# Gates computed in pairs at a chunk's end, experts' base in two banks, first columns of the scan inputs all at once

## The chip, the cores and the metric

The kernel runs on one core of a Trainium2 chip. The metric is device time in microseconds (us) of one execution: 1579.77 us, the median of 3 runs (1578.48 to 1580.84). The engines are named as the profile names them: PE (TensorE, with PEld for its weight loads), DVE (VectorE), ACT (ScalarE), POOL (GpSimd) and SP (SyncE, which issues DMAs).

## The reference

Two layers over 2048 tokens of width 512. Layer 0 is a block-masked linear layer and a SwiGLU network; the change does not touch it. Layer 1 is a selective state-space block followed by a mixture of LoRA experts:

```
proj = h @ W_in.T;  x, gate = proj[..., :1024], proj[..., 1024:]
x = silu(causal 4-tap convolution of x)
ts, Bm, Cm = rms-normalised parts of x @ W_x.T          # 32, 16 and 16 columns
dt = softplus(ts @ W_dt.T + b_dt);  A = -exp(A_log)
def step(state, inp):                                     # over the 2048 tokens, in order
    dA = exp(dt_t[..., None] * A)                         # 1024 channels x 16 states
    state = state * dA + (dt_t * u_t)[..., None] * B_t[:, None, :]
    y = einsum('bdn,bn->bd', state, C_t)
y = (ys + x * D) * silu(gate);   x = x + ga * (y @ W_out.T)
h = layernorm(x) * (1 + cb) + sb
base = h @ base_W.T;  probs = softmax(h @ router_W.T);  top 2 of 8 experts, weights renormalised
mid = (h @ lora_A) * weight of the expert;   out = x + gb * (base + 2 * mid @ lora_B)
```

## The kernel before

Layer 1 works in 8 chunks of 256 tokens. Channels lie on the 128 partitions in 8 blocks, two groups of 4 (DG). A chunk's scan has 32 **slots** (`STEPS`): slot s treats group s // 16 and state s % 16. In each slot

- POOL forms the scan's input `dbu` = dt·u·B (`db`, L1958: one product of 128x1024) and then adds to two of its columns what the last chunk's state carries in (the **head**, L1962: 128x2, behind a wait for the product). It may be 4 slots ahead of the scan (`AHEAD`);
- ACT forms the decays exp(dt·A) in PSUM (`exps`, L1664, two halves of two ACTIVATEs, each waiting for the half scan before) and saves the last column of the scan before (`keep_state`, L1677, the carry);
- DVE runs the scan along the tokens (`scans`, L2130, two halves of 128x512; two blocks of channels lie one behind the other in one scan, which is why the second block's first column must hold the folded-in old state);
- PE transposes the states of one slot (`turn_h`, L1445, 8 matmuls), and DVE one slot later adds them, weighted by C, to the output (`add_state`, L2143, two of 128x512). For the first 4 states of each group it goes another way: POOL multiplies by C (`weigh_h`, L1980), PE sums in PSUM (`add_h`, L1433), and ACT copies the sum out (`join_acc`, L1821) in slot 5 and 21; only then are PSUM's banks free for the slots' transposes. h has a ring of 4 buffers, so scan s waits until slot s-4 has been read.

Around the scan of chunk i run three more stages, placed into slots by tables: the input stage of the chunk ahead (n = i+1: x tiles, convolution, gates, W_x, rms, dt), and the output stage of the chunk behind (p = i-1: output projection, layer norm, router, experts). All orders are static: each engine executes its own program in the order written, and semaphores hold it where data are missing. Names the text uses:

- `gate_tile(n, m)`, gates m = 0 to 7: 12 matmuls and a bias (L159 to L161, L1359) into a quarter of a bank of ps_m; `gate_tanh` (ACT, L1744, 128x256) and `make_sg` (DVE, L2179, 128x256) follow. `GA_AT` puts gates 0 to 3 in slots 17, 19, 20, 21 of the chunk before, `GB_AT` gates 4 to 7 in slots 0 and 2 of the chunk itself.
- `turn_y`/`make_y` (L1455, L2225) gate and finish two blocks of y; `YB_AT` puts blocks 4 and 6 of the chunk behind in slots 0 and 2. `turn_in_a` (L1307) transposes the new chunk's input, for its first half into ps_s, the bank that `turn_y` uses. DVE's `low` (L2149) takes the rests of it.
- `out_projection(p, q)`, q = 0 to 7 (L1469): q 0 and 1 in slots 30 and 31 (`WO_NEXT`), the others in slots 1 to 7 (`WO_AT`).
- `experts(p, q)`, q = 0 to 3 (`BASE_AT`, slots 22, 27, 28, 29), all in one bank (ps_o): the base product, then the tokens themselves (L1533), then the LoRA part (L1535), then ACT's copy `base_out` (L1807) before the second half may begin. `turn_mid` (slot 26) makes the LoRA part's input.
- `rms_pow` (POOL, L2015 and L2017) and `rms_apply` (DVE, L2192, L2195) normalise B, C and ts in slots 21 to 23; `dt_log`/`dt_add` (ACT L1768, POOL L2025) finish dt, `dt_u` (L2061) gives dt·u, `first_decay` and `fold_carry` (ACT L1671, POOL L1970) give the columns that the heads add.
- `inv_std_a` (POOL, L1997 to L2003) and `normalise` (ACT, L1702) make the layer norm of the chunk that comes in.

## Time and profile before

| | |
|---|---|
| median of 3 runs | 1579.77 us |
| profiled execution | 1580.56 us |
| span from its first to its last instruction | 1578.8 us, granted TensorE clock 0.954 |
| busy: PE, PEld | 1382.6 us (88%), 991.9 us (63%) |
| busy: DVE | 1260.6 us (80%) |
| busy: ACT | 911.6 us (58%) |
| busy: POOL | 1079.1 us (68%) |

The shares are means over two layers of different kind. Layer 0 and layer 1's start end at some 536 us of the span, where DVE's first scan begins; from there on 8 chunks follow. The rows below are of layer 1. In a timeline a row has the start, the duration, the engine, the line and the operation; `x2` joins two instructions of a kind, and a bracket gives idle time before the row and what ended it.

### The profile page before, as it was taken

The numbers are of one execution on the slowest core, as the hardware profiler recorded it, in microseconds if no ns is written. First come the engines' busy times: TensorE is split into PE (matmuls) and PEld (weight loads), VectorE is DVE, ScalarE is ACT, GpSimd is POOL, SyncE is SP. The second block draws the span as 40 slices with busy tenths as digits, with TensorE's granted clock in tenths as the row PEclk, the third lists the DMA queues.
The fourth block names the chain that finished last, engine by engine and source line by source line (L and its number), as shares of the span: only waits on it lengthen the run. The fifth ranks groups of instructions, "written<-read, shape, count | busy, mean of one in ns | idle before, by whom it ended". The sixth has DMA issues, their size and how long they took to land.

```text
span 1578.8 us, 25232 instructions
## 1 busy us (share of the span) xinstructions
PE 1382.6 (88%) x8773; PEld 991.9 (63%) x8773; DVE 1260.6 (80%) x1693; ACT 911.6 (58%) x2416; POOL 1079.1 (68%) x957
## 2 busy tenths in 40 slices
PE   6789999999999688699899799899899979978677
PEld 5467677767776466467567557557656746745543
DVE  4684674456434489999999999999999999999993
ACT  3332343324222766777777777687687687775651
POOL 0343243222323598898998998999899899899970
PEclk9699999999999889899999999999999999999588
DMA  9431221200001200200200110110020030020001
...
DMA packets 32389, 77.17 MB, mean 49 GB/s; under 512 B 3667, under 2 KB 4723, under 8 KB 31750
## 3 DMA queue, kind: packets, MB, share of 16 engines
...
## 4 chain that ended last, share of the span: by engine, by line
POOL 27%; PE 14%; DVE 13%; issue 7%; ACT 7%; DVEq 0%; POOLq 0%; ACTq 0%
POOL dbu L1958 15%; DVE h L2130 8%; POOL h L1980 6%; DVE acc L2143 4%; PE ps_o L1469 3%; PE ps_h L1445 3%; ACT ps_a L1664 2%; POOL dbu L1962 1%; PE ps_h L1433 1%; POOL dtu L2061 1%; POOL dt L2025 1%; PE ps_m L1408 1%; PE ps_m L159 1%; PE ps_m L161 1%; PE ps_m L160 1%
## 5 line engine op out<-in xcount | busy, mean ns | idle before, releaser
L2130 DVE TENSOR_TENSOR_SCAN h<-ps_a,carry,dbu 128x512 f32<-128x512 f32 x512 | 627.4, 1268 | 19.0 <-ACT carry L1677 7.1
L1958 POOL TENSOR_TENSOR dbu<-dtu,b_all 128x1024 f32<-128x1024 f32 x256 | 604.2, 2360 | 29.2 <-DVE h L2130 16.6
L1664 ACT ACTIVATE ps_a<-dt,a_neg 128x256 f32<-128x256 f32 (+1 forms) x1024 | 443.8, 467 | 149.3 <-DVE h L2130 148.8
L1445 PE MATMUL ps_h<-ident,h 128*128 128x128 f32 x1536 | 227.4, 291 | 108.5 <-DVE acc L2143 94.4
L1445 PEld LDWEIGHTS ps_h<-ident,h 128*128 128x128 f32 x1536 | 183.6, 149 | 160.9 <-DVE h L2130 118.6
L2143 DVE SCALAR_TENSOR_TENSOR acc<-ps_h,c_cur,acc 128x512 f32<-128x512 f32 x384 | 268.0, 740 | 7.8 <-PE ps_h L1445 7.6
L708 POOL TENSOR_TENSOR hid_l<-hid,hid_h 128x256 f16<-128x256 f32 (+1 forms) x88 | 77.4, 883 | 157.2 <-ACT hid_h L599 157.1
L1980 POOL TENSOR_TENSOR h<-h,c_all 128x1024 f32<-128x1024 f32 x64 | 150.9, 2358 | 13.5 <-ACT carry L1677 13.5
L591 ACT ACTIVATE sil<-ps_gu 128x256 f32<-128x256 f32 (+1 forms) x88 | 34.0, 386 | 180.7 <-PE ps_gu L161 180.7
L159 PE MATMUL ps_m<-h_h,wi_h 128*128 128x256 f16 x432 | 120.1, 278 | 6.3 <-PEq L149 2.4
L160 PE MATMUL ps_m<-h_l,wi_h 128*128 128x256 f16 x432 | 119.5, 277 | 0.0
L161 PE MATMUL ps_m<-h_h,wi_l 128*128 128x256 f16 x432 | 119.4, 276 | 0.0
L1469 PE MATMUL ps_o<-wo,y 128*128 128x512 f32 x224 | 107.3, 602 | 7.7 <-DVE y L2225 5.5
L159 PE MATMUL ps_gu<-h_h,g_h 128*128 128x256 f16 (+1 forms) x352 | 96.6, 274 | 2.9 <-DVE u_l L999 2.3
L161 PE MATMUL ps_gu<-h_h,g_l 128*128 128x256 f16 (+1 forms) x352 | 96.5, 274 | 0.0
L160 PE MATMUL ps_gu<-h_l,g_h 128*128 128x256 f16 (+1 forms) x352 | 96.5, 274 | 0.0
L159 PE MATMUL ps_gu<-h_h,u_h 128*128 128x256 f16 (+1 forms) x352 | 96.1, 273 | 0.0
L160 PE MATMUL ps_gu<-h_l,u_h 128*128 128x256 f16 (+1 forms) x352 | 96.0, 273 | 0.0
L161 PE MATMUL ps_gu<-h_h,u_l 128*128 128x256 f16 (+1 forms) x352 | 96.0, 273 | 0.0
L716 POOL COPY x<-x 128x1024 f32<-128x1024 f32 x8 | 8.8, 1094 | 119.2 <-issue 119.2
L1677 ACT ACTIVATE carry<-h 128x4 f32<-128x4 f32 x255 | 52.8, 207 | 54.7 <-DVE h L2130 53.3
L1408 PE MATMUL ps_m<-xw,diag_t 128*128 128x256 f32 x352 | 83.4, 379 | 0.0
...
## 6 DMA issues: line engine op xcount, KB each, us to landing
...
```

Source lines behind the costliest of these rows:

```text
L159: pe.matmul(out, lh, rh, start=(first and k == 0), stop=False)
L160: pe.matmul(out, lh, rl, start=False, stop=False)
L161: mm = pe.matmul(out, ll, rh, start=False, stop=(last and k == n - 1))
L708: nc.gpsimd.tensor_tensor(hid_l[0:rows, m], hid[0:rows, m % RING], hid_h[0:rows, m], ALU.subtract)\
L1408: pe.matmul(x_bank(m, first), diag_t[:, m, tap], xw[:, m % 2, tap:tap + CH], start=(tap == 0), stop=False)
L1445: tr = pe.transpose(ps_h[:, t, j * P:(j + 1) * P], h[:, s % RING, j, t * P:(t + 1) * P], W["ident"][:])
L1469: mm = pe.matmul(ps_o[:], y[:, k, tok], W["wo"][:, k], start=(k == 0), stop=(k == KI - 1))
L1664: ex = nc.scalar.activation(ps_a[:, j, j % 2:], dt[:, m, j % 2:], ACT.Exp, scale=a_neg[:, m, st:st + 1])
L1958: nc.gpsimd.tensor_tensor(dbu[:, s % AHEAD], dtu[:], b_all[:, st, :].unsqueeze(1).to_broadcast([P, DG, CH]), ALU.mult).then_inc(S["db_mul" ...
L1980: nc.gpsimd.tensor_tensor(h[:, s % RING], h[:, s % RING], c_all[:, s % NS, :].unsqueeze(1).to_broadcast([P, DG, CH]), ALU.mult).then_inc(S ...
L2130: nc.vector.tensor_tensor_scan(h[:, s % RING, two].rearrange("p j t -> p (j t)"), ps_a[:, two].rearrange("p j t -> p (j t)"), dbu[:, s % A ...
L2143: op = nc.vector.scalar_tensor_tensor(part, ps_h[:, t], c_t, part, ALU.mult, ALU.add)
```

## The change

Gates are made two at a time: the matmuls of gates m and m+1 fill the two halves of one bank, and one ACTIVATE and one DVE instruction of 128x512 treat both. Gates 2 and 3 move to slot 28, 4 and 5 to slots 30 and 31 of the chunk ahead; 6 and 7 go to slot 0. Output projection q 1 moves from slot 31 to slot 0. The experts' base is built in two banks (ps_o and ps_s) in slots 22 to 26, `turn_mid` goes to slot 27 and another bank, the token and LoRA parts to slots 27 and 29. The scan inputs' first columns are made by POOL for 16 slots at once (`old_state`, `first_inputs`, from a new small tile b0 that PE and ACT make with tsb), ACT copies them into dbu for two slots at a time (`heads`), and POOL's product leaves column 0 out. `first_decay` for the first chunk falls away, since its old state is zero. The first and the last chunk keep tables of their own.

```diff
-GB_AT = {0: (4, 5), 2: (6, 7)}
+GB_FIRST = {0: (4, 5), 2: (6, 7)}
-WO_AT = {1: (2,), 3: (3,), 4: (4,), 5: (5,), 6: (6,), 7: (7,)}
-WO_NEXT = {30: (0,), 31: (1,)}
+WO_AT = {0: (1,), 1: (2,), 3: (3,), 4: (4,), 5: (5,), 6: (6,), 7: (7,)}
+WO_NEXT = {30: (0,)}
-GA_AT = {17: (0,), 19: (1,), 20: (2,), 21: (3,)}
+GA_AT = {17: (0,), 19: (1,), 28: (2, 3), 30: (4,), 31: (5,)}
-MID_AT = 26
-BASE_AT = {22: (0,), 27: (1,), 28: (2,), 29: (3,)}
+MID_AT = 27
+BASE_AT = {22: (0,), 24: (1,), 25: (2,), 26: (3,)}
+TOK_AT = {27: (0, 1)}
+LB_AT = {29: (0, 1)}
...
-        return ps_m[:, m % 2, 0:CH]
+        return ps_m[:, m // 2 % 2, m % 2 * CH:(m % 2 + 1) * CH]
+
+    def gate_pair(m):
+        return ps_m[:, m // 2 % 2].rearrange("p (k t) -> p k t", k=2)
+
+    def base_bank(t):
+        return ps_s if t else ps_o
...
+            elif m == 6:
+                pe.wait_ge(S["dt_abs"], n * KI + KI)
+                pe.wait_ge(S["gate_sg"], n * KI + 4)
...
-                if s == 0:
-                    for m in GB_AT[0]:
+                if first:
+                    for m in GB_FIRST.get(s, ()):
                         gate_tile(i, m)
+                elif s == 0:
+                    for q in WO_AT[0]:
+                        out_projection(p, q)
+                    gate_tile(i, 6)
                 if p is not None:
                     for m in YB_AT.get(s, ()):
                         turn_y(p, m)
-                if s:
-                    for m in GB_AT.get(s, ()):
-                        gate_tile(i, m)
+                if s == 0 and not first:
+                    gate_tile(i, 7)
...
+            if s % 2 == 0:
+                heads(i, s)
...
+        def heads(i, s):
+            act.wait_ge(S["fold_done"], (i * 2 + s // NS + 1) * 3)
+            if i or s >= AHEAD:
+                act.wait_ge(S["scan_half"], i * (2 * STEPS) + 2 * (s - AHEAD + 2))
+            nc.scalar.activation(dbu[:, s % AHEAD:s % AHEAD + 2, :, 0], fold[:, s:s + 2, :], ACT.Copy)
...
+        def gate_tanh(i, m):
+            act.wait_ge(S["gate_mm"], value(i, KI, m + 1))
...
+            nc.scalar.activation(th[:], gate_pair(m), ACT.Tanh, scale=0.5 / WS).then_inc(S["gate_th"], 2)
...
+                    gate_tanh(n, 2)
...
+            if p is not None and s == 29:
+                base_out(p, 0)
+            if p is not None and s == 31:
+                base_out(p, 1)
...
-            nc.gpsimd.tensor_tensor(dbu[:, s % AHEAD], dtu[:],
-                                    b_all[:, st, :].unsqueeze(1).to_broadcast([P, DG, CH]), ALU.mult).then_inc(S["db_mul"], 1)
-            pool.wait_ge(S["db_mul"], value(i, STEPS, s))
-            head = dbu[:, s % AHEAD].rearrange("p (a b) t -> p a b t", b=2)[:, :, 1, 0]
-            nc.gpsimd.tensor_tensor(head, head, fold[:, s, :], ALU.add).then_inc(S["dbu_done"], 1)
+            nc.gpsimd.tensor_tensor(dbu[:, s % AHEAD, :, 1:], dtu[:, :, 1:],
+                                    b_all[:, st, 1:].unsqueeze(1).to_broadcast([P, DG, CH - 1]), ALU.mult).then_inc(S["dbu_done"], 1)
...
+            op = nc.gpsimd.tensor_tensor(fold[:, steps, :], dtu[:, :, 0].unsqueeze(1).to_broadcast([P, NS, DG]),
+                                         b0[:].unsqueeze(2).to_broadcast([P, NS, DG]), ALU.mult)
...
+            nc.gpsimd.tensor_tensor(odd, odd, decay0[:, g * 2:g * 2 + 2, :].rearrange("p a n -> p n a"), ALU.add)\
+              .then_inc(S["fold_done"], 1)
...
+            nc.vector.scalar_tensor_tensor(sg[:, m:m + 2], th[:], 1.0, gate_pair(m), ALU.add, ALU.mult).then_inc(S["gate_sg"], 2)
...
+                if s == 0 and not first:
+                    make_sg(i, 2)
...
+                if s == (3 if first else 2):
+                    make_sg(i, 4)
+                if s == 4:
+                    make_sg(i, 6)
```

Order on POOL, slots 19 to 23 of a middle chunk, before (h<-h,c_all is `weigh_h`, dbu<-dbu,fold a head, mse and rms are `rms_pow`):

```order
L1980 TENSOR_TENSOR h<-h,c_all 128x1024
L1958 TENSOR_TENSOR dbu<-dtu,b_all 128x1024
L1962 TENSOR_TENSOR dbu<-dbu,fold 128x2
L1980 TENSOR_TENSOR h<-h,c_all 128x1024
L1958 TENSOR_TENSOR dbu<-dtu,b_all 128x1024
L1962 TENSOR_TENSOR dbu<-dbu,fold 128x2
L1980 TENSOR_TENSOR h<-h,c_all 128x1024
L1958 TENSOR_TENSOR dbu<-dtu,b_all 128x1024
L1962 TENSOR_TENSOR dbu<-dbu,fold 128x2
L2015 TENSOR_SCALAR mse<-msq 128x6
L2017 TENSOR_TENSOR rms<-mse,mhalf 128x6
```

The same place on POOL in the changed kernel:

```order
L2043 TENSOR_TENSOR h<-h,c_all 128x1024
L2008 TENSOR_TENSOR dbu<-dtu,b_all 128x4x255
L2043 TENSOR_TENSOR h<-h,c_all 128x1024
L2008 TENSOR_TENSOR dbu<-dtu,b_all 128x4x255
L2043 TENSOR_TENSOR h<-h,c_all 128x1024
L2008 TENSOR_TENSOR dbu<-dtu,b_all 128x4x255
L2078 TENSOR_SCALAR mse<-msq 128x6
L2080 TENSOR_TENSOR rms<-mse,mhalf 128x6
```

The heads are gone from POOL's row of instructions; nothing took their place here.

Order on ACT at the end of a middle chunk, before, from `dt_log` (ab<-ab) over the last slot's decays (ps_a) to the next chunk's first ones (x<-ps_o is `base_out`):

```order
L1768 ACTIVATE ab<-ab 128x1024
L1664 ACTIVATE ps_a<-dt,a_neg 128x256
L1664 ACTIVATE ps_a<-dt,a_neg 128x255
L1677 ACTIVATE carry<-h 128x4
L1664 ACTIVATE ps_a<-dt,a_neg 128x256
L1664 ACTIVATE ps_a<-dt,a_neg 128x255
L1890 ACT_TABLE_LOAD
L1807 ACTIVATE x<-ps_o 128x512
L1664 ACTIVATE ps_a<-dt,a_neg 128x256
L1664 ACTIVATE ps_a<-dt,a_neg 128x255
```

The same place on ACT in the changed kernel (th<-ps_m is the tanh of gates 2 and 3, x<-ps_s the second `base_out`, dbu<-fold are `heads`):

```order
L1818 ACTIVATE ab<-ab 128x1024
L1858 ACTIVATE x<-ps_o 128x512
L1700 ACTIVATE ps_a<-dt,a_neg 128x256
L1700 ACTIVATE ps_a<-dt,a_neg 128x255
L1720 ACTIVATE carry<-h 128x4
L1700 ACTIVATE ps_a<-dt,a_neg 128x256
L1700 ACTIVATE ps_a<-dt,a_neg 128x255
L1941 ACT_TABLE_LOAD
L1788 ACTIVATE th<-ps_m 128x512
L1858 ACTIVATE x<-ps_s 128x512
L1708 ACTIVATE dbu<-fold 128x8
L1700 ACTIVATE ps_a<-dt,a_neg 128x256
```

The first `base_out` now stands ahead of the last slot's decays, and behind the table load the tanh of a pair and a copy of first columns have come in ahead of the next chunk's decays.

Order on DVE over slots 0 to 4 of a middle chunk, before (h is a scan of two halves, y and sg as above, x,x_sum adds the first half of the output projection):

```order
L2130 SCALAR_TENSOR_TENSOR h<-ps_a,carry,dbu 128x512 x2
L2143 SCALAR_TENSOR_TENSOR acc<-ps_h,c_cur,acc 128x512 x2
L2130 SCALAR_TENSOR_TENSOR h<-ps_a,carry,dbu 128x512 x2
L2225 SCALAR_TENSOR_TENSOR y<-ps_s,sg 128x512
L2130 SCALAR_TENSOR_TENSOR h<-ps_a,carry,dbu 128x512 x2
L2179 SCALAR_TENSOR_TENSOR sg<-th,ps_m 128x256 x2
L2130 SCALAR_TENSOR_TENSOR h<-ps_a,carry,dbu 128x512 x2
L2225 SCALAR_TENSOR_TENSOR y<-ps_s,sg 128x512
L2130 SCALAR_TENSOR_TENSOR h<-ps_a,carry,dbu 128x512 x2
L2179 SCALAR_TENSOR_TENSOR sg<-th,ps_m 128x256 x2
L2231 SCALAR_TENSOR_TENSOR x,x_sum<-ps_o,x 128x512
```

The same place on DVE in the changed kernel:

```order
L2194 SCALAR_TENSOR_TENSOR h<-ps_a,carry,dbu 128x512 x2
L2243 SCALAR_TENSOR_TENSOR sg<-th,ps_m 128x512
L2207 SCALAR_TENSOR_TENSOR acc<-ps_h,c_cur,acc 128x512 x2
L2194 SCALAR_TENSOR_TENSOR h<-ps_a,carry,dbu 128x512 x2
L2293 SCALAR_TENSOR_TENSOR y<-ps_s,sg 128x512
L2194 SCALAR_TENSOR_TENSOR h<-ps_a,carry,dbu 128x512 x2
L2243 SCALAR_TENSOR_TENSOR sg<-th,ps_m 128x512
L2194 SCALAR_TENSOR_TENSOR h<-ps_a,carry,dbu 128x512 x2
L2293 SCALAR_TENSOR_TENSOR y<-ps_s,sg 128x512
L2194 SCALAR_TENSOR_TENSOR h<-ps_a,carry,dbu 128x512 x2
L2243 SCALAR_TENSOR_TENSOR sg<-th,ps_m 128x512
L2299 SCALAR_TENSOR_TENSOR x,x_sum<-ps_o,x 128x512
```

Three pairs of gates now stand here, where two did; the pair that came in (gates 2 and 3) stood as two single instructions in slots 22 and 23 before.

## Rows read from the trace of the kernel before

**Rows 1.** The chain that ended last: shares of the span by engine.

```profile
POOL 27%; PE 14%; DVE 13%; issue 7%; ACT 7%; DVEq 0%; POOLq 0%; ACTq 0%
```

**Rows 2.** One chunk: its us, then PE, PEld, DVE, ACT, POOL busy (instructions), TensorE clock, DMA.

```profile
986.86:1113.05 126.19, 113.44 (x706) 81.74 (x705) 120.40 (x152) 93.85 (x258) 116.87 (x99) 0.97 0.11 35
```

**Rows 3.** The chain in order of time, one stretch (start, us, what).

```profile
986.86 2.36 POOL h L1980
...
1051.38 0.72 POOL rstd L1999
```

**Rows 4.** Groups of instructions: line, operation, count, busy us, mean ns, idle before.

```profile
L1962 POOL TENSOR_TENSOR dbu<-dbu,fold 128x2 f32<-128x2 f32 x256 | 49.7, 194 | 20.1
L1970 POOL TENSOR_TENSOR fold<-decay,carry 128x32 f32<-128x32 f32 x15 | 4.3, 288 | 0.0
L1677 ACT ACTIVATE carry<-h 128x4 f32<-128x4 f32 x255 | 52.8, 207 | 54.7 <-DVE h L2130 53.3
```

**Rows 5.** Timeline of POOL, pieces of one chunk.

```profile
914.57 2.35 POOL L1958 TENSOR_TENSOR dbu<-dtu,b_all 128x1024 f32<-128x1024 f32 x1
...
917.15 2.36 POOL L1958 TENSOR_TENSOR dbu<-dtu,b_all 128x1024 f32<-128x1024 f32 x1
...
996.66 2.36 POOL L1980 TENSOR_TENSOR h<-h,c_all 128x1024 f32<-128x1024 f32 x1
998.99 2.37 POOL L1958 TENSOR_TENSOR dbu<-dtu,b_all 128x1024 f32<-128x1024 f32 x1
...
1006.95 1.34 POOL L2017 TENSOR_TENSOR rms<-mse,mhalf 128x6 f32<-128x6 f32 x1
```

**Rows 6.** Timeline of DVE, pieces of the same chunk.

```profile
918.17 2.45 DVE L2130 TENSOR_TENSOR_SCAN h<-ps_a,carry,dbu 128x512 f32<-128x512 f32 x2
...
924.72 0.69 DVE L2225 SCALAR_TENSOR_TENSOR y<-ps_s,sg 128x512 f32<-128x512 f32 x1 [0.44 <-PE ps_s L1455]
...
928.03 0.75 DVE L2179 SCALAR_TENSOR_TENSOR sg<-th,ps_m 128x256 f32<-128x256 f32 x2 [0.25 <-ACT th L1744]
...
931.54 0.67 DVE L2225 SCALAR_TENSOR_TENSOR y<-ps_s,sg 128x512 f32<-128x512 f32 x1
...
943.38 0.69 DVE L2149 TENSOR_TENSOR h_l<-ps_m,h_h 128x512 f16<-128x512 f32 x1 [1.30 <-ACT h_h L1707]
943.99 1.40 DVE L2143 SCALAR_TENSOR_TENSOR acc<-ps_h,c_cur,acc 128x512 f32<-128x512 f32 x2
...
1007.92 0.42 DVE L2179 SCALAR_TENSOR_TENSOR sg<-th,ps_m 128x256 f32<-128x256 f32 x1 [1.46 <-ACT th L1744]
1008.32 0.23 DVE L2192 TENSOR_TENSOR ssn<-ps_s,rms 128x64 f32<-128x64 f32 x1
...
1037.29 2.45 DVE L2130 TENSOR_TENSOR_SCAN h<-ps_a,carry,dbu 128x512 f32<-128x512 f32 x2
...
1040.96 2.45 DVE L2130 TENSOR_TENSOR_SCAN h<-ps_a,carry,dbu 128x512 f32<-128x512 f32 x2
```

**Rows 7.** Timeline of PE, pieces around the next chunk's start, at 1044.63.

```profile
1033.26 1.02 PE L1535 MATMUL ps_o<-lb,mid_t 128*128 128x512 f32 x2
1034.12 1.04 PE L1445 MATMUL ps_h<-ident,h 128*128 128x128 f32 x8
...
1048.65 0.28 PE L1359 MATMUL ps_m<-ones,rows 2*128 2x256 f16 x1
...
1050.28 0.28 PE L1359 MATMUL ps_m<-ones,rows 2*128 2x256 f16 x1
...
1058.73 0.66 PE L1307 MATMUL ps_s<-ident,xn 128*128 128x128 f32 x4 [0.35 <-DVE y L2225]
```

**Rows 8.** Timeline of ACT over the end of the chunk.

```profile
1040.83 1.28 ACT L1890 ACT_TABLE_LOAD   x1
1042.12 0.60 ACT L1807 ACTIVATE x<-ps_o 128x512 f32<-128x512 f32 x1
1042.62 0.87 ACT L1664 ACTIVATE ps_a<-dt,a_neg 128x256 f32<-128x256 f32 x2
```

More of the change, by code:

```diff
@@ L1364, in dt_tile @@
                 pe.wait_ge(S["tsb_done"], n + 1)
-            if m in (0, 2):
-                pe.wait_ge(S["gate_sg"], n * KI + (m // 2 + (1 if first else 3)))
-            elif m % 2 == 0:
+                pe.wait_ge(S["gate_sg"], n * KI + 2)
+            if m > 2 and m % 2 == 0:
                 pe.wait_ge(S["dt_abs"], n * KI + (m - 2))
@@ L1559, in iteration @@
                         convolve(n, m)
-                if p is not None:
+                if p is not None and s:
                     for q in WO_AT.get(s, ()):
@@ L1585, in iteration @@
                         x_tile(n, m, False)
-                if p is not None and s == MID_AT:
-                    turn_mid(p)
+                if p is not None and s == (MID_LAST if n is None else MID_AT):
+                    turn_mid(p, n)
                 if p is not None:
-                    for q in BASE_AT.get(s, ()):
+                    for q in (BASE_LAST if n is None else BASE_AT).get(s, ()):
                         experts(p, q)
+                    for t in (TOK_LAST if n is None else TOK_AT).get(s, ()):
+                        tokens(p, t)
+                    for t in (LB_LAST if n is None else LB_AT).get(s, ()):
+                        lora(p, t)
                 if n is not None:
@@ L1779, in ss_in @@
             act.wait_ge(S["wx_mm"], n + 1)
-            nc.scalar.activation(ss_t[:], wx_bank(first), ACT.Copy).then_inc(S["ss_in"], 1)
+            nc.scalar.activation(ss_t, wx_bank(first), ACT.Copy).then_inc(S["ss_in"], 1)
         def squares(n):
@@ L1849, in others @@
                 normalise(p, x3, S["nmr_b"], S["norm_b"])
-            for m in at_slot(GB_AT, s):
-                gate_tanh(i, m)
+            if s == (2 if first else 0):
+                gate_tanh(i, 4)
+            if s == (3 if first else 2):
+                gate_tanh(i, 6)
             if n is not None:
@@ L1861, in others @@
             if n is not None and s == WX_AT + 1:
+                ss_in(n)
+            if n is not None and s == WX_AT + 3:
                 gate_tanh(n, 0)
-                ss_in(n)
             if n is not None and s == WX_AT + 2:
@@ L1964, in fold_carry, with old_state @@
-        def fold_carry(n, g, first=False):
-            pool.wait_ge(S["decay0_done"], n * 2 + (g + 1))
-            if not first:
+            nc.gpsimd.tensor_tensor(dbu[:, s % AHEAD, :, 1:], dtu[:, :, 1:],
+                                    b_all[:, st, 1:].unsqueeze(1).to_broadcast([P, DG, CH - 1]), ALU.mult).then_inc(S["dbu_done"], 1)
+        def old_state(n, g):
+            pool.wait_ge(S["decay0_done"], n * 2 + g)
+            if n:
                 pool.wait_ge(S["carry_done"], n * STEPS if g else (n - 1) * STEPS + NS)
@@ L2075, in others @@
             if s == 12:
-                fold_carry(i, 1, first)
+                old_state(i, 1)
             if s == NS - 1:
                 dt_u(i, 1)
+                first_inputs(i, 1)
             if n is not None and s == STEPS - 3:
@@ L2081, in others @@
             if n is not None and s == STEPS - 1:
+                old_state(n, 0)
                 dt_u(n, 0)
-                fold_carry(n, 0)
+                first_inputs(n, 0)
         def iteration(i, p, n, first):
@@ L2274, in iteration @@
                     make_y(i, m)
-                if n is not None:
-                    for m in at_slot(GA_AT, s, 2):
-                        make_sg(n, m)
+                if n is not None and s == WX_AT + 4:
+                    make_sg(n, 0)
                 if p is not None:
```

151 lines of the change are left out of this document (83 added, 68 removed).

## The prediction

> **What bounds the kernel now.** I read the page's chain of waits first: more of the span goes through POOL (27%) than through any other engine [rows 1]. The busy time of one chunk, from the product of slot 16 to that of the next chunk, says why: DVE is busy for 120.40 and POOL for 116.87 of 126.19 us [rows 2]. Two engines are nearly full, so what is removed from one counts only where the other waits for it. The chain in order of time shows where: from 986.86 to 1051.38 it is POOL alone, instruction behind instruction [rows 3], some 65 us of the chunk's 126; the other 60 us pass through ACT, DVE and PE. Last I read DVE's timeline for its waits, since DVE has only 126.19 - 120.40 = 5.8 us of them to lose. The reader is to see: 0.44 ahead of the first y and 0.25 ahead of gates 4 and 5, both in the chunk's first slots; 1.30 ahead of the rest of the new input (h_l) in slot 6; 1.46 ahead of gate 2 in slot 22 [rows 6]. In slots 24 to 31 there is none: scans follow each other 1040.96 - 1037.29 = 3.67 us apart [rows 6].
>
> **The change part by part**, for one pass from one product of slot 16 to the next.
>
> *Heads.* POOL's product with its head takes 917.15 - 914.57 = 2.58 us from start to start; an instruction of the same size without one, 998.99 - 996.66 = 2.33 [rows 5]. A head costs 0.25 (0.19 busy [rows 4] and the wait for its product). The changed order has none, and the product is 4x255 wide. That shape is not in the trace: it cannot save more than 4 of 1024 columns, 0.01; above I take 0.25 longer as the end, which would eat the head's gain. I take 2.33, since the nearest row already reads one operand by blocks.
> Between 986.86 and the end of rms (1006.95 + 1.34 = 1008.29 [rows 5]) stand 4 heads, 1.0 us. DVE applies the rms at 1008.32 [rows 6], so this product of POOL's decides there together with gate 2, for which DVE waited 1.46. Gate 2 leaves this place, gates 0 and 1 become a pair one slot earlier (0.6 for the 0.4 of one). DVE is then ready at 1008.32 - 0.4 - 1.46 + 0.2 = 1006.7, the rms at 1007.3: the rms decides, **-1.0**. Gate 3, in slot 23, leaves too; of its 0.3 I take half, **-0.15**, because the add behind it then waits for PE's transposes.
>
> *First columns at once.* `old_state` is the old 128x32 instruction (0.29 [rows 4]) moved ahead of dt·u; the 128x64 and the second 128x32 are new, 0.3 to 0.4 each by that row: 0.7 more at each group's end, against 16 heads, 4.0. POOL gains 3.3 between 986.86 and 1051.38 and stops deciding at the chunk's start.
>
> *Pairs of gates.* Two DVE instructions of 128x256 took 0.75 together; a 128x512 one that also reads PSUM took 0.67 to 0.69 [rows 6]. So a pair saves 0.07, and 4 pairs 0.3 a chunk; it is in the steps here.
> The Trainium skill, Perfetto Trace Analysis, section "Optimizing Scalar/DVE Operations", puts a data-access cost on every DVE instruction, some 125 ns with PSUM, so that a pair would save 0.125. By that the sum would be 4 x 8 x 0.055 = 1.8 us lower (an estimate); the rows of this trace have 0.07, and I go by them.
>
> *Slots 24 to 31, PE.* A gate's matmuls take 1050.28 - 1048.65 = 1.63, a slot's transposes 1.04, a half's LoRA part 1034.12 - 1033.26 = 0.86 [rows 7]. Slot 28 with two gates has 1.04 + 3.26 = 4.3 of 3.67: 0.6 late, and slot 29 with two LoRA parts (2.8) makes it up. DVE does not feel that: it adds a slot's states only after the scan of the next, over 2 us later.
>
> *End of the chunk, ACT.* Before: table load at 1040.83, `base_out` 1042.12, decays from 1042.62, their first half ready at 1043.5 [rows 8]; DVE's scan began one slot of 3.67 behind the scan at 1040.96 [rows 6], at 1044.63. The slack was 1.1. Now a pair's tanh (0.5, as `base_out`, which also reads 512 columns of PSUM) and a `heads` (0.2 by the carry's row [rows 4]) come in, and the first `base_out` stands ahead of the last slot's decays, where it waits for PE's LoRA part, which stands behind the two gates of slot 28: some 0.8 later than ACT gets there. 0.5 + 0.2 + 0.8 - 1.1 = **+0.4**. Ends: 0, if ACT makes up its lateness, to 2.5, if PE is another 2 us behind.
>
> *Start of the chunk.* From 918.17 to y's second block (931.54 + 0.67) DVE needed 14.0 [rows 6]. The 0.44 goes: only gate 6 stands ahead of the first `turn_y`, not two gates behind a q 1 that was late. The 0.25 goes, as the tanh of gates 4 and 5 is now done a slot earlier, out of the way of ACT's layer norm; and so does about 0.5 that the next scan lost to the same queue (the sg rows end at 928.8 and leave 2.8 to the second y at 931.54, for a scan of 2.4). Gates 2 and 3 come in, +0.6. Sum: -0.44 - 0.25 - 0.5 - 0.1 + 0.6 = **-0.7**. Behind this y nothing gains: PE waited for it (0.35 at 1058.73 [rows 7]; that row is one chunk later, at 932.3 here), and from there transposes, three parts of the output projection and three sums of states follow, word for word as before, up to ACT's join and the h_l at 943.38 [rows 6]. So the 1.30 ahead of it stays, and grows, since DVE gets there sooner.
>
> *The rest.* Slots 7 to 16, the DMAs (SP's queue is unchanged; the scratch store waits for the same tsb) and the base's second bank are taken at nothing: the base's matmuls are the same ones, two slots earlier, where slots of 1.04 + 0.9 + 1.7 just fit into 3.67.
>
> **Sum.** -1.0 - 0.15 + 0.4 - 0.7 = -1.45 a pass; chunks 0 to 7 have 7 passes: -10.2. The opening of chunk 0 runs behind POOL too: 7 heads less `first_inputs` (7 x 0.25 - 0.6), -1.2. In the last chunk 3 heads stand between its product of slot 16 and the join, of which I take -0.5. Together -11.9. The profiled execution took 1580.56; 1580.56 - 11.9 = 1568.7. It stands 0.8 over the median of the runs, so the forecast for a median is **1568 us**, 0.7% faster. Its own range is 1561 to 1576.
>
> **Rivals.**
> *POOL's gain arrives whole.* The chain of waits runs through POOL for 65 us of a chunk, and 3.3 come off: 7 x 3.3 + 1.7 = 24.8, 1555 us. For it: [rows 1, 3]. Against it: DVE has but 5.8 us of waits, and PE's chain behind y ends as late as POOL's products do, as PE waits for DVE there and not for POOL [rows 7].
> *Slower: ACT's queue at the chunk's end.* The first `base_out` holds up the last slot's decays until PE has done the LoRA part, and behind it table load, tanh, second `base_out`, `heads` and the next chunk's first decays stand in one row; what they are later than the slack of 1.1, DVE's first scan is later, 7 times. From 1.85 us of stall (instead of 0.4) the passes gain nothing; at 2.5 they lose 7 x 0.65 - 1.7 = 2.9: 1583 us. For it: slots 24, 26 and 28 fill PE to 3.6 to 4.3 of 3.67, so a late PE stays late until slot 29. Against it: the chain before does not pass there, and slots 27 and 29 leave room.
> *No change: the product of 4x255 is slower by what the head cost.* Then the -1.0 falls away, and the opening's and the last chunk's parts: 7 x -0.45 = -3.2, 1576.6 us. For it: the shape and its start one column in are in no row. Against it: the product and `weigh_h` already read one operand by blocks, and both take 2.36 [rows 5].
> The Trainium skill, GPSIMD Engine Reference, section "Performance pitfalls for Q7 kernels", has reads cost half more per element where the step exceeds 8 bytes. The product's step stays 4 bytes, so by that rule this rival doesn't come; no run here shows it yet, and it keeps most of its chance.
>
> **How the numbers follow.** What a measurement of this kernel can tell from no change is 0.2%, 3.2 us: below 1576.6 is faster, above 1582.9 slower. Forecast 0.60; POOL's gain whole 0.13; no change 0.14; slower 0.13. Faster: 0.60 + 0.13 = 0.73, less a little for the forecast's upper edge, 0.72. Same: 0.14 and that edge, 0.16. Slower: 0.12, as the slower case's near end still lies in no change. The range of 8 in 10 reaches from the first rival, 1555, to the slower one, leaving the outer half of each out: 1554 to 1582.
>
> **What would show it.** In the profile after: POOL's products 2.33 from start to start with no 128x2 between them; the rms's end some 21.4 - 1.0 = 20.4 behind slot 16's product and DVE's next instruction right behind it; no wait ahead of gate 2; a wait of DVE's first scan for ACT's decays of about 0.4 at each chunk's start; no wait for the first y; y's second block 13.3 behind the first scan; the wait ahead of h_l still there, longer than 1.30; one pass at about 124.7 for 126.19. It is wrong if that wait is gone and the pass is near 123, or if the first scan waits 2 us for ACT, or if products start 2.5 apart.

## The result and the profile after

| | before | after |
|---|---|---|
| median of 12 runs | 1580.96 us | 1578.64 us |
| lowest to highest | 1578.48 to 1584.09 | 1574.36 to 1579.98 |
| profiled execution, its span | 1580.56, 1578.8 us | 1578.83, 1577.0 us |
| busy: PE, DVE, POOL | 1382.6, 1260.6, 1079.1 us | 1387.5, 1259.4, 1038.1 us |

The ratio is 0.9977 (0.9967 to 0.9986): 2.3 us faster, where 11.9 were forecast. That is less than the 3.2 us which the prediction itself took as the least that can be told from no change. POOL was relieved of 41 us, and the gain that was forecast for a pass can be found in the trace; in chunks 2 to 7 it is lost again at one place, which the forecast had taken over "word for word as before". (Chunks are counted from 0.)

The chain of waits of the changed kernel, shares by engine, and one pass of it (from one product of slot 16 to the next; columns as in [rows 2]):

```profile
PE 24%; DVE 19%; POOL 8%; issue 8%; ACT 8%; DVEq 0%; ACTq 0%; POOLq 0%
```

```profile
988.11:1114.47 126.36, 114.32 (x710) 81.59 (x709) 120.49 (x148) 95.14 (x271) 111.80 (x72) 0.97 0.10 35
```

The chain has left POOL (27% in [rows 1], 8% here) for PE and DVE. POOL has 5.1 us less to do in a pass (116.87 in [rows 2]), but the pass is 126.36 for 126.19: nothing of POOL's gain is left in it.

Where a pass differs is seen from the starts of DVE's scans. From slot 22 to slot 24 a chunk takes 9.8 for 11.1, a gain of 1.3. The scans of slots 22 and 24 in chunk 4, before and then after:

```profile
1130.36 2.46 DVE L2130 TENSOR_TENSOR_SCAN h<-ps_a,carry,dbu 128x512 f32<-128x512 f32 x2 [0.15 <-ACT carry L1677]
...
1141.48 2.46 DVE L2130 TENSOR_TENSOR_SCAN h<-ps_a,carry,dbu 128x512 f32<-128x512 f32 x2
```

```profile
1131.86 2.45 DVE L2194 TENSOR_TENSOR_SCAN h<-ps_a,carry,dbu 128x512 f32<-128x512 f32 x2
...
1141.67 2.45 DVE L2194 TENSOR_TENSOR_SCAN h<-ps_a,carry,dbu 128x512 f32<-128x512 f32 x2
```

From slot 31 to the next first scan it takes 4.15 for 3.67, a loss of 0.5. From the first scan to the h_l it is 26.03 for 25.21, a loss of 0.8, although the second y there came 0.84 earlier. That last stretch holds the answer. PE's timeline after, in the chunk whose first scan starts at 918.85, from the transposes of the second y on (compare [rows 7]), and below it stretches of 2 us (us, busy times of PE, PEld, DVE, ACT and POOL, then the granted TensorE clock):

```profile
929.48 0.60 PE L1474 MATMUL ps_s<-ident,acc 128*128 128x128 f32 x4
932.11 0.66 PE L1323 MATMUL ps_s<-ident,xn 128*128 128x128 f32 x4 [2.03 <-DVE y L2293]
932.60 3.34 PE L1488 MATMUL ps_o<-wo,y 128*128 128x512 f32 x4
935.74 1.31 PE L1452 MATMUL ps_h<-ident,h 128*128 128x128 f32 x8
```

```profile
930.00:932.00 2.00, 0.07 (x1) 0.00 (x0) 2.00 (x3) 2.00 (x7) 2.00 (x2) 1.00 0.00 0
932.00:934.00 2.00, 1.89 (x6) 1.02 (x7) 1.20 (x2) 1.62 (x5) 2.00 (x2) 0.72 0.00 0
934.00:936.00 2.00, 2.00 (x5) 0.82 (x4) 1.91 (x4) 1.47 (x5) 2.00 (x2) 0.50 0.00 0
936.00:938.00 2.00, 2.00 (x19) 2.00 (x18) 1.42 (x3) 0.99 (x3) 2.00 (x2) 0.93 0.00 0
```

And the kernel before at the same place, PE's output projection q 3 and one of the 2 us stretches:

```profile
932.75 1.88 PE L1469 MATMUL ps_o<-wo,y 128*128 128x512 f32 x4
```

```profile
934.00:936.00 2.00, 2.00 (x16) 1.67 (x15) 2.00 (x4) 1.64 (x6) 2.00 (x2) 1.00 0.00 0
```

Before, two gates stood between the transposes of the second y and the point where PE needs it, and PE waited 0.35. Now gates 6 and 7 both stand in slot 0, ahead of q 2; PE waits 2.03, and behind this wait the granted clock is 0.50 from 934 to 936: TensorE's lower level, 1.2 GHz for 2.4. The four matmuls of q 3 take 3.34 for 1.88. That is 1.46, and the sum of states behind them 0.27 more. This happens at the start of chunks 2 to 7, not of chunk 1, where the wait is 1.93. The Trainium skill, TensorE: Matmul & The Clock Gate, section "Part 1: The HAM clock gate", says that the array runs at a full or a half rate by how busy PE has lately been; the trace agrees on the two rates, with 1.00 and 0.50.

DVE's timeline shows what that does (compare [rows 6]):

```profile
918.85 2.46 DVE L2194 TENSOR_TENSOR_SCAN h<-ps_a,carry,dbu 128x512 f32<-128x512 f32 x2 [0.39 <-ACT carry L1720]
...
931.39 0.66 DVE L2293 SCALAR_TENSOR_TENSOR y<-ps_s,sg 128x512 f32<-128x512 f32 x1
932.85 2.46 DVE L2194 TENSOR_TENSOR_SCAN h<-ps_a,carry,dbu 128x512 f32<-128x512 f32 x2 [0.80 <-ACT carry L1720]
...
937.25 2.46 DVE L2194 TENSOR_TENSOR_SCAN h<-ps_a,carry,dbu 128x512 f32<-128x512 f32 x2 [0.58 <-POOL dbu L2008]
...
941.16 2.46 DVE L2194 TENSOR_TENSOR_SCAN h<-ps_a,carry,dbu 128x512 f32<-128x512 f32 x2 [0.86 <-PE ps_h L1452]
944.88 0.69 DVE L2213 TENSOR_TENSOR h_l<-ps_m,h_h 128x512 f16<-128x512 f32 x1 [1.27 <-ACT h_h L1750]
```

The second y is done at 932.05, 13.20 behind the first scan (14.04 before). From there to the h_l it takes 12.83 for 11.17. The 0.80 ahead of scan 4 is not the clock's: the kernel gate7_later below, whose clock stays at 1.00 here, has it too. What the clock adds are the 0.58 ahead of scan 5 and most of the 0.86 ahead of scan 6. The 0.58 is put down to POOL, but POOL's product for that slot had ended at 932.5; what ended 0.2 ahead of the scan is PE's late sum of states (935.74 + 1.31), which has to read the ring's buffer first. The same three scans in gate7_later:

```profile
933.77 2.46 DVE L2194 TENSOR_TENSOR_SCAN h<-ps_a,carry,dbu 128x512 f32<-128x512 f32 x2 [0.80 <-ACT carry L1720]
...
937.34 2.45 DVE L2194 TENSOR_TENSOR_SCAN h<-ps_a,carry,dbu 128x512 f32<-128x512 f32 x2
...
940.54 2.46 DVE L2194 TENSOR_TENSOR_SCAN h<-ps_a,carry,dbu 128x512 f32<-128x512 f32 x2 [0.16 <-PE ps_h L1452]
```

### The profile page after: what moved, and what is told of

The parts are those of the page before. It is cut to its first block, busy times and chain, and to the rows that moved or that the text cites. A ratio compares the mean times of both kernels' runs of the same rounds, so it can differ in the third digit from the quotient of the medians.

```text
span 1577.0 us, 25195 instructions
## 1 busy us (share of the span) xinstructions
PE 1387.5 (88%) x8789; PEld 993.2 (63%) x8789; DVE 1259.4 (80%) x1662; ACT 922.2 (58%) x2519; POOL 1038.1 (66%) x731
## 3 DMA queue, kind: packets, MB, share of 16 engines
q8 instruction: 70, 1.15, 0.3%
## 4 chain that ended last, share of the span: by engine, by line
PE 24%; DVE 19%; POOL 8%; issue 8%; ACT 8%; DVEq 0%; ACTq 0%; POOLq 0%
DVE h L2194 12%; PE ps_h L1464 7%; DVE acc L2207 5%; POOL dbu L2008 4%; PE ps_o L1488 4%; POOL h L2043 4%; ACT ps_a L1700 3%; PE ps_h L1452 2%; PE ps_m L165 1%; PE ps_m L1387 1%; PE ps_m L166 1%; PE ps_m L167 1%; PE ps_m L1427 1%; ACT xn L1745 1%; ACT ab L1825 1%
## 5 line engine op out<-in xcount | busy, mean ns | idle before, releaser
L2008 POOL TENSOR_TENSOR dbu<-dtu,b_all 128x1020 f32<-128x1020 f32 x256 | 598.1, 2356 | 35.8 <-DVE h L2194 35.8
L1464 PE MATMUL ps_h<-ident,h 128*128 128x128 f32 x1536 | 225.9, 288 | 92.1 <-DVE acc L2207 72.1
L1464 PEld LDWEIGHTS ps_h<-ident,h 128*128 128x128 f32 x1536 | 178.2, 147 | 146.7 <-DVE h L2194 113.5
L1488 PE MATMUL ps_o<-wo,y 128*128 128x512 f32 x224 | 116.6, 646 | 2.0 <-DVE y L2293 2.0
L1452 PEld LDWEIGHTS ps_h<-ident,h 128*128 128x128 f32 x512 | 60.5, 146 | 47.8 <-POOL h L2043 28.5
L1452 PE MATMUL ps_h<-ident,h 128*128 128x128 f32 x512 | 70.3, 282 | 21.5 <-POOL h L2043 21.5
```

Of the source, the lines that this page charges most:

```text
L1452: tr = pe.matmul(ps_h[:, t, j * P:(j + 1) * P], h[:, s % RING, j, t * P:(t + 1) * P], W["ident"][:], is_transpose=True, start=(begin and j ...
L1464: tr = pe.transpose(ps_h[:, t, j * P:(j + 1) * P], h[:, s % RING, j, t * P:(t + 1) * P], W["ident"][:])
L1488: mm = pe.matmul(ps_o[:], y[:, k, tok], W["wo"][:, k], start=(k == 0), stop=(k == KI - 1))
L2008: nc.gpsimd.tensor_tensor(dbu[:, s % AHEAD, :, 1:], dtu[:, :, 1:], b_all[:, st, 1:].unsqueeze(1).to_broadcast([P, DG, CH - 1]), ALU.mult). ...
```

## Experiments

Times are medians, with the ratio to the kernel before, which ran beside each of them. "Pass" is the time between first scans of neighbouring chunks (chunks 2 to 6, which have no odd neighbour); "wait" and "q 3" are PE's at the chunk's start.

| kernel | median, us | ratio (95%) | pass | wait | q 3 |
|---|---|---|---|---|---|
| before | | | 126.1 to 126.5 | 0.35 | 1.88 |
| after | 1578.64 | 0.9977 (0.9967 to 0.9986) | 126.3 to 126.6 | 2.03 | 3.3 to 3.5 |
| gate7_later | 1572.29 | 0.9941 (0.9926 to 0.9956) | 124.8 to 126.0 | 1.08 | 1.88 |
| both_waits_filled | 1570.63 | 0.9937 (0.9922 to 0.9952) | 124.8 to 125.3 | 1.08 | 1.88 |
| heads_only | 1577.70 | 0.9978 (0.9964 to 0.9991) | 125.7 to 126.1 | 0 | 1.88 |
| tables_only | 1588.43 | 1.0054 (1.0036 to 1.0072) | 126.3 to 126.4 | 1.94 | 1.88 |
| tables_again | 1585.17 | 1.0023 (1.0009 to 1.0037) | 126.3 to 126.4 | 1.94 | 1.88 |
| after_again | 1578.16 | 0.9970 (0.9957 to 0.9983) | 126.3 to 126.6 | 2.03 | 3.0 to 3.3 |
| base_out_later | 1569.90 | 0.9925 (0.9910 to 0.9940) | 124.6 to 125.4 | 1.08 | 1.88 |
| base_q0_earlier | 1574.25 | 0.9957 (0.9941 to 0.9973) | 125.2 to 125.7 | 1.08 | 1.88 |
| filler_only | 1571.11 | 0.9934 (0.9915 to 0.9953) | 124.8 to 126.0 | 0.72 | 1.88 |
| filler_small | 1572.42 | 0.9938 (0.9913 to 0.9962) | 124.8 to 125.2 | 1.81 | 1.88 |
| filler_slot21 | 1570.87 | 0.9929 (0.9913 to 0.9944) | 124.8 to 125.1 | 1.08 | 1.88 |
| all_three | 1566.58 | 0.9898 (0.9880 to 0.9917) | 124.5 to 124.9 | 1.08 | 1.88 |

**gate7_later.** Work for the wait: gate 7 goes behind the transposes of the second y.

```diff
-                if s == 0 and not first:
+                if s == 2 and not first:
                     gate_tile(i, 7)
```

> The changed kernel with one move: the matmuls of gate 7 stand behind the transposes of blocks 6 and 7 of y (slot 2) and not ahead of q 2 (slot 0), so PE has 1.6 us of work where it waits 2.03 us for DVE's second y. Theory (the wait lets TensorE's clock fall): the wait ahead of the transposes of the new input falls to about 0.9, the four matmuls of q 3 take 1.88 again and not 3.34, the granted clock is 1.00 there, ACT's join comes 1.65 earlier behind the first scan (22.7 for 24.35), a pass of chunks 2 to 6 takes 126.33 - 1.65 = 124.7, and with 1.3 in chunk 7 the whole is 9.5 lower than the changed kernel: 1569 us. Rival 1 (the clock falls for another reason, as the load of the two gates ahead of it, which now stand closer): q 3 still takes 3.3 and the time stays at 1578 to 1579. Rival 2 (the clock comes back but the next wait, for POOL or ACT, takes the gain): q 3 takes 1.88, and a pass still 126.

PE at the start of chunk 3 (first scan at 919.77), and the clock there:

```profile
933.03 0.66 PE L1323 MATMUL ps_s<-ident,xn 128*128 128x128 f32 x4 [1.08 <-DVE y L2293]
933.52 1.88 PE L1488 MATMUL ps_o<-wo,y 128*128 128x512 f32 x4
```

```profile
933.00:935.00 2.00, 1.97 (x8) 1.21 (x9) 1.23 (x2) 1.54 (x5) 2.00 (x2) 1.00 0.00 0
```

The clock stays, and passes of chunks 2 and 3 take 124.80: 1.5 less, where the theory had 1.65. Rivals 1 and 2 fall by their own signs (q 3 takes 1.88, the pass is shorter); but gate 7 no longer stands beside gate 6 here, so that the load of the two gates is ruled out only by the next two kernels. The whole came 6.3 lower, not 9.5. Chunks 4 and 5 took 125.3 and 126.0, with falls of the clock at another place (slots 22 to 24), and chunk 7 gained 0.8 instead of 1.3.

**filler_only, filler_small.** gate7_later also moved q 2 and a sum of states. So here nothing moves; PE only gets transposes that nobody reads.

```diff
+                if s == 2 and not first:
+                    pe.wait_ge(S["gate_sg"], i * KI + 6)
+                    for k in range(12):                    # filler_small: range(2)
+                        pe.transpose(ps_m[:, 0, k % 4 * P:(k % 4 + 1) * P], W["ident"][:], W["ident"][:])
```

> The changed kernel with nothing moved: 12 transposes of the identity, whose result nobody reads, stand on PE behind the transposes of the second blocks of y (slot 2), in a bank of the gates that is free there; 1.3 us of work in PE's wait of 2.03. Theory (the wait itself lets the clock fall): the wait is 0.7, q 3 takes 1.88, the clock is 1.00 there, passes of chunks 2 to 6 take 124.8 as in gate7_later, and the time is that of gate7_later, 1572 to 1573, though 96 matmuls were added. Rival (what helped in gate7_later was that q 2, the sum of states and the second y came earlier, and the clock only followed): q 3 still takes 3 or more, 1578 or above.

> As filler_only with 2 transposes in place of 12, 0.2 us of work. The wait would be 1.8, under the 1.93 to 1.97 behind which the clock did not fall in chunk 1 of the changed kernel and in the passes of tables_only, and over the 1.08 of gate7_later. Theory (between 1.97 and 2.03 of wait lies all the difference at this place): no fall, passes of 124.8, 1572 to 1573. Rival (the clock needs more work than that, and the short waits of tables_only kept it for another reason): falls at the starts of chunks 2 to 6 as in the changed kernel, 126.3, 1578.

PE in filler_small, chunk 3:

```profile
931.77 0.38 PE L1588 MATMUL ps_m<-ident 128*128 128x128 f32 x2
933.97 0.66 PE L1323 MATMUL ps_s<-ident,xn 128*128 128x128 f32 x4 [1.81 <-DVE y L2297]
934.46 1.88 PE L1488 MATMUL ps_o<-wo,y 128*128 128x512 f32 x4
```

Both reach gate7_later's time, and the clock stays at 1.00 at the start of each of their chunks 1 to 7. (12 transposes in seven chunks are 84, not the 96 of the expectation.) Two transposes without a purpose, which take 0.38 us in PE's row and 0.22 off its wait in each of seven chunks, are worth some 6 us (1572.42 for 1578.64); besides them and the wait for their bank nothing of the program differs from the changed kernel. That settles the cause: the fall of the clock behind PE's wait, and not where the gate or q 2 stand.

**both_waits_filled.** The opening has such a place too. PE after, ahead of chunk 0, and the clock:

```profile
526.68 4.51 PE L1387 MATMUL ps_m<-tsb,w_dt 128*128 128x256 f32 x12 [1.87 <-ACT tsb L1840]
531.51 1.13 PE L1387 MATMUL ps_m<-tsb,w_dt 128*128 128x256 f32 x4 [0.31 <-ACT ab L1806]
```

```profile
528.00:530.00 2.00, 2.00 (x6) 1.46 (x5) 0.00 (x0) 1.08 (x2) 0.00 (x0) 0.50 0.48 164
```

```diff
+        gate_tile(0, 2, True)
         pe.wait_ge(S["w1_loaded"], 16 * 3)
         for m in range(KI):
             dt_tile(0, m, True)
-        gate_tile(0, 2, True)
         gate_tile(0, 3, True)
```

> As gate7_later, and in the opening ahead of chunk 0 the matmuls of gate 2 stand ahead of the dt matmuls, where PE waits 1.87 us for tsb. Theory: the clock stays at 1.00 there too, the 16 dt matmuls end 1.5 earlier, and so does the first scan (537.5 for 538.98): 1567.5 us, 1.5 lower than gate7_later. Rival (the opening's end is set by something else, POOL or the table load): the first scan stays at 539 and the time is that of gate7_later.

```profile
524.87 1.97 PE L1387 MATMUL ps_m<-tsb,w_dt 128*128 128x256 f32 x8 [0.34 <-issue]
527.14 2.11 PE L1387 MATMUL ps_m<-tsb,w_dt 128*128 128x256 f32 x8 [0.31 <-ACT ab L1806]
```

The 16 matmuls end 4.39 behind their start, for 5.95 after. From the transposes ahead of the rms to the first scan it is 16.76 us, for 18.33 after and 16.50 before. The theory holds there, with 1.57; the medians of this kernel and gate7_later are 1.7 apart, though their intervals overlap. (The start of these transposes itself lies between 517.2 and 523.3 in the profiles of the kernels of this study, ahead of anything that they change.)

**heads_only, tables_only.** The change's two halves by themselves. heads_only is the kernel before with `old_state`, `first_inputs`, b0, `heads` and the product of 4x255; tables_only is the kernel before with all the rest.

```diff
-            nc.gpsimd.tensor_tensor(head, head, fold[:, s, :], ALU.add).then_inc(S["dbu_done"], 1)
+            if s % 2 == 0:
+                heads(i, s)
```

```diff
-GA_AT = {17: (0,), 19: (1,), 20: (2,), 21: (3,)}
+GA_AT = {17: (0,), 19: (1,), 28: (2, 3), 30: (4,), 31: (5,)}
```

> The kernel before with only the scan inputs' first columns changed (made for 16 slots at once, copied in by ACT, no heads on POOL); gates, base and tables as before. Theory (neither half of the change gains alone at slot 23): the rms comes 1.0 earlier, but gate 2's tanh is as late as before and DVE waits for it as before (1.4), so a pass gains at most 0.1; the opening may gain 1: 1579 to 1580 us, 1 to 2 lower than before. PE's wait at the chunk's start stays at 0.35, with the clock at 1.00. Rival (POOL's gain counts by itself): 1.0 a pass and 1.7 at the ends, 1572. Rival (POOL's gain arrives whole): 1556.

> The kernel before with only the gates in pairs, the base in two banks and the new tables; POOL's heads as before. Theory: at the chunk's start 0.8 is gained up to the second y, PE then waits over 2 us, its clock falls and 1.65 is lost up to the join; at the chunk's end 0.5 is lost to ACT; in slots 22 to 24 only 0.3 is gained, since POOL's rms comes at 1008.3 as before: +1.0 a pass in 6 passes and +1.5 in the opening, 1588 us (7 slower than before). Heads and tables would then be +6 apart if added, and -2.3 together. Rival (the two halves add up): heads_only and tables_only together come to -2.3, so this one to 1579 to 1580.

DVE in slot 23 of chunk 3, first of heads_only, then of tables_only, then of after:

```profile
1007.23 0.42 DVE L2204 SCALAR_TENSOR_TENSOR sg<-th,ps_m 128x256 f32<-128x256 f32 x1 [1.47 <-ACT th L1755]
1007.57 0.22 DVE L2217 TENSOR_TENSOR ssn<-ps_s,rms 128x64 f32<-128x64 f32 x1
```

```profile
1008.30 0.22 DVE L2235 TENSOR_TENSOR ssn<-ps_s,rms 128x64 f32<-128x64 f32 x1 [1.66 <-POOL rms L2056]
```

```profile
1008.46 0.23 DVE L2260 TENSOR_TENSOR ssn<-ps_s,rms 128x64 f32<-128x64 f32 x1 [0.47 <-POOL rms L2080]
```

At slot 23 of chunk 3 the theory held to 0.01: without the heads alone DVE waits 1.47 for gate 2 (1.46 in [rows 6]), without gate 2 alone 1.66 for the rms, and only without both is it 0.47. (In the chunks around it the wait for gate 2 is 1.32, for 1.22 before.) Slots 22 to 24 take 11.1, 11.3 and 9.8. At the chunk's start it is the other way round: either half alone brings the second y to 13.20, as both do, so the gain of 0.84 is there once and not twice. heads_only keeps 0.4 a pass of it, which I had not expected, and came 3.4 lower, not 1 to 2. Its chunk 0 takes 125.88 for 129.54 before, while its opening is 1.0 longer, with a fall of the clock (last section).

tables_only hit the forecast 1588, but not by its reason. In its profiled execution (1583.0, the fastest of six) PE's wait is 1.94, and the clock does not fall behind it in chunks 1 to 6 (at the start of chunk 7 it does); a pass takes 126.3 all the same, since slots 22 to 24 lose 0.2 and the end 0.4. In slots 22 to 24 the granted clock is 0.50 for some 7 us in each of chunks 1 to 6. What makes its other runs up to 10 us slower was to be seen in a second profile:

> tables_only once more, for a second profile: its first one (1583.0 us, the fastest of its six times; the median is 1588.4, the slowest 1592.9) has a wait of PE's of 1.94 to 1.96 at the chunks' starts and no fall of the clock behind it in chunks 1 to 6. Theory (its times differ by how many chunk starts have the fall, 1.65 each): the profiled execution stands above 1583.0 by 1.65 times the number of chunk starts 1 to 6 at which the clock falls to 0.50, give or take 2; with all six it would be 1592.9. Rival (the spread comes from elsewhere, as the first layer): falls and time have nothing to do with each other.

It shows the same: no fall at the starts of chunks 1 to 6 (1584.94, with the first scan 2.0 later, ahead of the chunks). With no fall in either profile, the theory on the spread is neither shown nor refuted; no execution above 1585 us was profiled, and the spread stays unexplained.

**after_again.** The changed kernel once more.

> The changed kernel once more, for a second profile (the first: 1578.8 us with falls at the starts of chunks 2 to 7, the wait ahead of them 2.03; none in chunk 1, where the wait is 1.93). Theory: 1578.8 less 1.65 for each of these starts at which the clock does not fall this time, give or take 3 for the opening. Rival: the same falls at another time.

The profiled execution takes 1579.42 us. The falls are the same, at the starts of chunks 2 to 7 and in the opening, none at the start of chunk 1 (wait 1.93). So at these places the fall comes back with the program. In slots 22 to 24 it does not: the clock falls there in chunks 3, 5 and 6 of the first profile, and in chunks 1 to 6 of the second.

**base_q0_earlier, filler_slot21.** PE waits for ACT's join in slot 22 too. The first takes work from the next slot, the second adds work that nobody uses.

```diff
-BASE_AT = {22: (0,), 24: (1,), 25: (2,), 26: (3,)}
+BASE_AT = {21: (0,), 24: (1,), 25: (2,), 26: (3,)}
```

> both_waits_filled with the first quarter of the base (six matmuls, 1.3 us) in slot 21 instead of 22, ahead of the last sum of states. Theory (PE's wait of 2.05 to 2.13 for ACT's join in slot 22 lets the clock fall there too, as in the passes of gate7_later where slots 22 to 24 take 10.3 and 10.7 instead of 9.8): the wait is 1.6, the clock does not fall in slots 22 and 23, the transposes behind the wait take 1.1 and not 1.5 to 1.9, slots 22 to 24 take 9.8 in every chunk; some 0.3 a pass on average, 2 lower than both_waits_filled, 1568.5 us. Rival (the sum of states, 0.5 later, holds up the join): slots 20 to 22 longer by 0.5 a pass, 1573.

PE and DVE at slot 23 of chunk 4:

```profile
1133.92 1.94 PE L1464 MATMUL ps_h<-ident,h 128*128 128x128 f32 x8 [2.44 <-DVE acc L2207]
```

```profile
1135.05 1.60 DVE L2207 SCALAR_TENSOR_TENSOR acc<-ps_h,c_cur,acc 128x512 f32<-128x512 f32 x2 [0.61 <-PE ps_h L1464]
```

Neither theory nor rival, though the time of 1574.25 lies near the rival's: the wait in slot 22 is 1.56 and the clock holds there, and the join is not late; but the quarter of the base that went is missing where it stood. PE now waits 2.44 ahead of slot 23's transposes, the clock falls there, and DVE waits 0.61 for them.

```diff
+                if s == 21 and p is not None and n is not None:
+                    pe.wait_ge(S["rl_done"], p + 1)
+                    for k in range(12):
+                        pe.transpose(ps_o[:, k % 4 * P:(k % 4 + 1) * P], W["ident"][:], W["ident"][:])
```

> both_waits_filled with 12 transposes of the identity into the free bank ps_o behind the last sum of states in slot 21, in PE's wait of 2.05 to 2.13 for ACT's join; the base stays where it was, unlike base_q0_earlier, where the wait only moved on to slot 24 (2.44, and the clock fell there). Theory: the clock does not fall in slots 22 and 23, the transposes behind the wait take 1.1 and not 1.9, slots 22 to 24 take 9.8 in chunks 1 to 6: 0.3 a pass on average, 1569. Rival (the fall only moves on to the wait of 2.26 in slot 24, and DVE waits there): slots 22 to 24 take 10.1 or more, 1571 to 1574.

PE in slot 22, chunk 3, of both_waits_filled, then of filler_slot21:

```profile
1002.27 1.94 PE L1464 MATMUL ps_h<-ident,h 128*128 128x128 f32 x8 [2.05 <-ACT acc L1872]
```

```profile
1002.27 1.47 PE L1635 MATMUL ps_o<-ident 128*128 128x128 f32 x12
1004.48 1.06 PE L1464 MATMUL ps_h<-ident,h 128*128 128x128 f32 x8 [0.73 <-ACT acc L1876]
```

The passes do as forecast: 124.78 to 124.83 in chunks 2 to 5, where both_waits_filled had 124.79 to 125.30. As the falls in slots 22 to 24 vary from profile to profile, one profile is thin evidence for that; all_three below, with the same filler, has slots 22 to 24 at 9.8 or less in chunks 1 to 6 again. The median does not show it (1570.87 and 1570.63): some 1 us over the whole is less than the ends of the program vary.

**base_out_later, all_three.** The 0.39 ahead of the first scan. ACT after, at the end of the chunk (compare [rows 8]):

```profile
1039.54 0.60 ACT L1858 ACTIVATE x<-ps_o 128x512 f32<-128x512 f32 x1 [1.37 <-PE ps_o L1562]
1040.04 0.87 ACT L1700 ACTIVATE ps_a<-dt,a_neg 128x256 f32<-128x256 f32 x2
...
1043.11 0.60 ACT L1788 ACTIVATE th<-ps_m 128x512 f32<-128x512 f32 x1
1043.60 0.59 ACT L1858 ACTIVATE x<-ps_s 128x512 f32<-128x512 f32 x1
1044.08 0.22 ACT L1708 ACTIVATE dbu<-fold 128x8 f32<-128x8 f32 x1
1044.17 0.88 ACT L1700 ACTIVATE ps_a<-dt,a_neg 128x256 f32<-128x256 f32 x2
```

```diff
                 if s == 30:
+                    if p is not None:
+                        base_out(p, 0)
                     nc.scalar.preload_act_table_set("exp_and_others")
...
-            if p is not None and s == 29:
+            if p is not None and n is None and s == 29:
                 base_out(p, 0)
```

> both_waits_filled with the first base_out one slot later on ACT, behind the decays of the chunk's last slot and ahead of the table load. Theory (ACT's queue at the chunk's end is late because the first base_out holds up the last slot's decays by 1.37 until PE has done its LoRA part): the decays start 1.4 earlier, the row behind them ends 0.4 to 0.5 earlier, DVE's first scan waits for nothing, and slot 31 to the next first scan is 3.7 for 4.15: 0.4 x 6 passes = 2.5 lower than both_waits_filled, 1568 us. Rival (the table load and what follows set the end whatever stands ahead of them, or q 0 then waits for the bank): the first scan still waits 0.4, 1570.6 us.

> filler_slot21 with the first base_out one slot later (as in base_out_later): gate 7 and gate 2 in PE's waits, the filler in slot 21. Theory: passes of 124.8 - 0.25 = 124.55 with slots 22 to 24 at 9.8 throughout; 1.5 lower than filler_slot21, 1569.4. Rival (what base_out_later gained at the end it loses at the next chunk's start, where its scan 4 came 0.16 later): 124.8, 1571.

The first scan waits no more, as the theory had it; of the 0.4, 0.16 go again up to slot 4 of the next chunk, and passes of 124.56 are left (chunk 3), 0.25 less; other chunks lose that again in slots 22 to 24. The median, 0.7 lower for a forecast 2.5, would not tell it from both_waits_filled. all_three is both_waits_filled with filler_slot21's filler and this: 124.55 in chunks 2 to 5, as forecast, and 1566.58 us, 1.0% under the kernel before. That is 2.8 under the forecast, which the passes do not explain: in its profile the opening starts 4.4 earlier than in filler_slot21's (517.15 for 521.58), ahead of anything that was changed.

## Why the prediction was wrong

By its own steps, in chunks 3 and 4:

- *Heads, rms and gate 2*, -1.15 forecast: slots 22 to 24 take 1.31 less, slots 8 to 22 0.14 more, -1.17 measured (chunk 4; chunk 3 of the kernel before is its longest pass, 126.46). The rms ends 20.31 behind slot 16's product (20.4 forecast), and DVE waits for it; products and their like stand 2.30 to 2.32 apart. The product of 4x255 takes 2.36 (below), the time of the old one: the rival "slower by what the head cost" falls. With the rule that the prediction cites there from the Trainium skill (GPSIMD Engine Reference, "Performance pitfalls for Q7 kernels") the trace agrees, as far as a step of 4 bytes goes.

```profile
L2008 POOL TENSOR_TENSOR dbu<-dtu,b_all 128x1020 f32<-128x1020 f32 x256 | 598.1, 2356 | 35.8 <-DVE h L2194 35.8
```

- *Pairs of gates*: a pair takes DVE 0.66 for 0.75 in two. The rows' estimate was 0.07 saved, that by the 125 ns of the Trainium skill (Perfetto Trace Analysis, "Optimizing Scalar/DVE Operations") 0.125; 0.09 lies between.
- *End of the chunk*, +0.4: 0.48 measured, with the wait of 0.39 for ACT. Right in place and mechanism (base_out_later), and in size partly by luck: the first `base_out` waits 1.37, for 0.8 in the sum, but 0.48 of that ACT would have waited for DVE anyway, as it does in base_out_later:

```profile
1035.69 0.87 ACT L1700 ACTIVATE ps_a<-dt,a_neg 128x256 f32<-128x256 f32 x2 [0.48 <-DVE h L2196]
```

- *Start of the chunk to the second y*, -0.7: -0.84 measured, y's second block 13.20 behind the first scan (13.3 forecast). But the cause was put too narrowly: heads_only has it without any change to the gates.
- *From the second y to the h_l*, 0 forecast: **+1.66 measured. This step failed.** The prediction read the row that says PE waits 0.35 there [rows 7] and that the order behind it is unchanged, and concluded that the durations are unchanged too. It had counted the gates that leave that place for DVE's sake, but not what PE's wait becomes when they are gone: 2.03, behind which TensorE's clock falls. That the clock falls behind waits could be seen in the trace of the kernel before (last section). Of the 1.66, 1.55 go when the clock is kept: gate7_later takes 11.28 there. The wait ahead of the h_l did not grow either (1.27); the time that the clock costs stands ahead of scans 5 and 6.
- *The opening*, -1.2: +1.83 up to the first scan, 1.57 of it a fall of the clock like that one and 0.26 the pair's one tanh, which now waits for both gates (tables_only, whose clock stays here, has 0.25); in chunk 0 1.0 came (128.56 for 129.54). The prediction had looked at POOL alone here, too.
- *The last chunk*, -0.5: -3.1, of which 2.9 stand behind its last scan. That tail takes 36.0 in the changed kernel and 36.1 in gate7_later, but 39.0 in filler_only, with the same program there (before: 38.9). In filler_only and before, the clock falls 122 us behind the chunk's first scan, in the changed kernel and gate7_later only 133 and 132 us behind it. Why it falls so in one and not in the other stays open, so this can't be counted as a gain of the change.

The four parts of a pass come to +0.13, for the -1.45 forecast. The profiled execution is 1.7 shorter after: passes of chunks 0 to 6 together give 1.2, the way to the first scan costs 2.6 (0.8 of it ahead of anything that was changed), and 3.1 come from the last chunk, so even the small gain that was measured is in good part luck.

With the clock kept, the same steps give what was forecast: 124.80 a pass in gate7_later and 124.78 in filler_slot21, for 124.7. The four kernels that change nothing else than PE's order or fillers to keep the clock (gate7_later, both_waits_filled, filler_only, filler_small) came out 8.8 to 11.0 lower than the kernel before beside them, for 11.9. The rival "POOL's gain arrives whole" fell for the reason given against it, and "slower" was one mechanism short: it looked for a stall at ACT, and PE had it.
